# A decoder layer on one core: transposed scores by turns of two heads, and a reordered head of the attention

## The edit

In `scores_t` both bank halves of a unit are taken first, and then the four matmuls go by turns: half 0 and half 1 of one context chunk, then of the next. Batch 1's rank moves from step 3 into the head (VectorE's `row_dots(1)` ahead of `k_lo_of`, ScalarE's `spread_weights(1)`, TensorE's `spread_rows(1)`, into another bank), GpSimd's `residual_1` ahead of `split_q(0)` and its `split_q(1)` from group 2 to the start of group 1, batch 1's statistics from step 5 to step 2, and batch 1's `v_proj` from ahead of the first scores to behind step 0's. `SIDE` has another order, and two places issue fewer fillers.

```diff
@@ -54,11 +54,12 @@
 
 
 
-SIDE = {0: (("k0", 1),), 1: (("k0", 2),), 2: (("k0", 3), ("q0", 1)), 3: (("k1", 0), ("q0", 2)),
-        4: (("k1", 1), ("k1", 2)), 5: (("k1", 3),), 8: (("q0", 3),), 9: (("x1T", 1),), 10: (("q1", 0),), 14: (("q1s", 0),),
-        18: (("q1s", 1),)}
-
-FILLED = (6, 7, 8)
+SIDE = {0: (("k0", 1),), 1: (("k0", 2),), 2: (("k0", 3), ("k1", 0)), 3: (("q0", 1), ("k1", 1)), 4: (("q0", 2), ("k1", 2)),
+        5: (("k1", 3),), 6: (("x1T", 1),), 7: (("q1", 0),), 8: (("q0", 3),), 9: (("q1s", 0),), 14: (("q1s", 1),)}
+
+STATS_1 = 2
+
+FILLED = (6, 7)
 
 
 CHAIN = ("oT", "hT", "attn", "x2T", "router")
@@ -192,7 +193,7 @@
 
         k_bank = (ring[1][:, 0, :], ring[1][:, 1, :])
         v_bank, k_sel_bank = (ring[0][:, 0, :], o_bank[:, :]), ring[0][:, 1, :]
-        rank_bank = (e_bank[0], o_bank)
+        rank_bank = (e_bank[0], e_bank[2])
         x1T_bank, q_first, q_bank = e_bank[2], e_bank[0][:, 0:T], e_bank[1][:, 0:T]
 
         g_bank, u_bank = (ring[0][:, 0, :], ring[1][:, 0, :]), (ring[0][:, 1, :], ring[1][:, 1, :])
@@ -366,11 +367,13 @@
                 nc.gpsimd.tensor_tensor(q_lo[:, b, :], q_sb[:, b, :], q_hi[:, b, :].bitcast(F32), ALU.subtract).then_inc(q_lo_ready, 1)
 
             done = 0
+            residual_1()
             split_q(0)
             for g in range(B * SETS):
+                if g == 1:
+                    split_q(1)
                 max_parts(g)
                 if g == 0:
-                    residual_1()
                     power(1, TT).then_inc(rstd_ready, 1)
                     pool.wait_ge(rstd_ready, 1)
                     for t in range(TT, 2 * TT):
@@ -380,7 +383,6 @@
                 if g == 1:
                     residual_2()
                 if g == 2:
-                    split_q(1)
                     link(nc.gpsimd.memset(earlier8[:, :, :, :], 1.0))
                     nc.gpsimd.affine_select(out=earlier8[:, :, :, :], in_=earlier8[:, :, :, :], compare_op=ALU.is_gt, fill=0.0,
                                             base=0, pattern=[[0, TT], [1, EXPERTS], [-1, EXPERTS]],
@@ -568,18 +570,16 @@
             k_hi_of(1)
             v_of(0)
             copy_x1t(0)
+            spread_weights(1)
             q_first_hi()
             act.wait_ge(one_rows_ready, 1)
             k_band_of(0)
-            v_of(1)
             copy_q(0)
             for n in range(FIRST_EXPERT):
                 if n in (17, 25, 33):
                     copy_o((n - 17) // 8)
                 if unit_of(n) is not None:
                     exps(unit_of(n))
-                if n == 0:
-                    spread_weights(1)
                 for item in SIDE.get(n, ()):
                     if item[0] == "x1T":
                         copy_x1t(1)
@@ -587,6 +587,8 @@
                         copy_q(1)
                     else:
                         empty(item)
+                if n == 0:
+                    v_of(1)
                 if n == 37:
                     tanh_of(0)
                 for g in range(B * SETS):
@@ -732,10 +734,11 @@
                 last = nc.vector.tensor_scalar(x1[:, t, :], pre_ln[:, t, :], picked[:, t, 0:1], picked[:, t, 1:2],
                                                ALU.subtract, ALU.mult)
             last.then_inc(x1_ready, 1)
+            row_dots(1).then_inc(rw_dots, 1)
             k_lo_of(0)
             k_lo_of(1)
-            row_dots(1).then_inc(rw_dots, 1)
             q_first_band()
+            rank_rows(1)
 
             def chain_src(kind, b):
                 if b == 0:
@@ -875,9 +878,7 @@
                 dve.wait_ge(scores_full, n + 1)
                 nc.vector.tensor_reduce(neg_max[:, g, t, 2 * jp:2 * jp + 2], ring[n % 2][:, :, :], AX.X,
                                         ALU.max, negate=True).then_inc(maxima, 1)
-                if n == 3:
-                    rank_rows(1)
-                if n == 5:
+                if n == STATS_1:
                     dve.wait_ge(residual_ready, 1)
                     statistics_of(pre_ln, TT)
                     variance_of(TT)
@@ -1001,8 +1002,8 @@
                              stop=True).then_inc(q_full, 1)
             pe.wait_ge(k_lo_ready, 1)
             nc.tensor.matmul(k_sel_bank, low(0, 1), k_lo[:, 0, :], start=False, stop=True).then_inc(k_sel_full, 1)
+            spread_rows(1)
             q_proj_into(q_bank, 0).then_inc(q_full, 1)
-            v_proj(1, range(SC))
 
             def scores(n):
                 dst = ring[n % 2]
@@ -1033,7 +1034,7 @@
 
                 i = SLOT_OF[item]
                 if i == 0:
-                    pe.wait_ge(x1t_ready, 1)
+                    pe.wait_ge(rank_done, 2)
                 elif i == 1:
                     pe.wait_ge(q_band_ready, 1)
                 elif i == 2:
@@ -1053,15 +1054,17 @@
                 b, s = divmod(g, SETS)
                 if u % 4 == 0:
                     pe.wait_ge(slot_act, taken_by_act(("max", g)))
-                for half in range(2):
-                    dst = take_slot(("half", u, half))
-                    j = 2 * jp + half
-                    band = slice(BAND * j, BAND * j + BAND)
-                    for cc in range(2):
-                        c = 2 * cp + cc
-                        last = nc.tensor.matmul(dst[:, T * cc:T * cc + T], k_band[band, b, s, P * c:P * c + P],
+
+                dsts = [take_slot(("half", u, half)) for half in range(2)]
+                for cc in range(2):
+                    c = 2 * cp + cc
+                    for half in range(2):
+                        j = 2 * jp + half
+                        band = slice(BAND * j, BAND * j + BAND)
+                        last = nc.tensor.matmul(dsts[half][:, T * cc:T * cc + T], k_band[band, b, s, P * c:P * c + P],
                                                 q_max[band, g % 2, :], start=True, stop=True, tile_position=(band.start, 0))
-                    last.then_inc(slot_full, 1)
+                        if cc == 1:
+                            last.then_inc(slot_full, 1)
 
             def max_rows(g):
                 dst = take_slot(("max", g))
@@ -1126,7 +1129,7 @@
             def x2_transposed(b):
                 dst, full = chain_dst("x2T", b)
                 if b == 0:
-                    keep_busy(dst, 3)
+                    keep_busy(dst, 1)
                 if b == 1:
                     pe.wait_ge(attn_ready, 2)
                 pe.wait_ge(x2_ready, b + 1)
@@ -1208,10 +1211,8 @@
                     scores_t(unit_of(n))
                 for item in SIDE.get(n, ()):
                     side(n, item)
-                if n == 2:
-
-                    pe.wait_ge(v_ready, 2)
-                    spread_rows(1)
+                if n == 0:
+                    v_proj(1, range(SC))
                 if n == CHAIN_AT[0][2]:
 
                     attn_out(0)
@@ -1221,7 +1222,7 @@
                 if n in FILLED:
                     if n == FILLED[0]:
 
-                        pe.wait_ge(rank_done, 2)
+                        pe.wait_ge(v_ready, 2)
                     keep_busy(o_bank, 2)
                 if n == FIRST_EXPERT - 1:
                     for part in EARLY_UP[n]:
```

## What the kernel has to compute

```python
# 1: rows whose router value is in the upper half get the flipped row added
rw = einsum('bld,d->bl', x, router_w[0]) + router_b[0]
topk_value, topk_index = top_k(rw, ROUTER_K)             # 128 of 256
output = zeros_like(x).at[barange, topk_index].set(x[barange, l - 1 - topk_index])
x = layernorm(x + output)
# 2: cross attention with ctx_1024
q = einsum('btd,hdk->bhtk', x, Wq) + bq;  k, v alike from ctx
weights = softmax(einsum('bhtk,bhsk->bhts', q, k) / sqrt(8))
x = layernorm(x + einsum('bhts,bhsk->bhtk', weights, v).reshape(...) @ Wo + bo)
# 3: top 2 of 8 experts by sigmoid(x @ Wr.T + rb), and a shared expert
x = layernorm(x + shared(x) + sum_e cw[..., e] * expert_e(x))
```

## The kernel as it stood

| what | value |
|---|---|
| median of 3 runs | 121.72 us (121.69 to 121.74) |
| the profiled execution's own time | 121.73 us |
| its span | 120.0 us |
| PE busy | 112.8 us, 94% |
| DVE busy | 92.0 us, 77% |
| ACT busy | 73.7 us, 61% |
| POOL busy | 51.4 us, 43% |
| granted TensorE clock, mean | 0.998 of full speed |

### One profiled run, no edit

One profiled execution on the slowest core, in us unless ns is written; L12 is line 12 of the kernel. 1 busy time (PEld: TensorE's weight loads), 2 busy tenths in 40 slices (PEclk: granted clock), 3 DMA queues, 4 the chain that ended last, 5 costly groups with the idle time before them and its releaser, 6 DMA issues.

```text
span 120.0 us, 2690 instructions
## 1 busy us (share of the span) xinstructions
PE 112.8 (94%) x982; PEld 86.4 (72%) x982; DVE 92.0 (77%) x194; ACT 73.7 (61%) x161; POOL 51.4 (43%) x105
## 2 busy tenths in 40 slices
PE   5998999899999999999999999999999999999920
PEld 5976756685455654655566577999999999999920
DVE  6599599987888888988852357975996799965672
ACT  0866685586988978988767573445465524645200
POOL 7952033489798938669302000222433204422211
PEclk9999999999999999999999999999999999999999
DMA  1847698000000000000000000000000000100001
GB/s 39 257 142 267 193 428 343 3 0 0 3 8 0 0 0 5 0 0 5 0 0 0 5 0 0 0 0 5 0 0 0 3 0 8 44 0 0 5 0 44
DMA packets 2877, 5.43 MB, mean 45 GB/s; under 512 B 432, under 2 KB 2224, under 8 KB 2480
## 3 DMA queue, kind: packets, MB, share of 16 engines
q1 hardware_dynamic: 2000, 4.40, 10.6%
q10 hardware_dynamic: 864, 0.85, 2.1%
HBM read 4.99 MB, written 0.26 MB: 44 GB/s over the span
## 4 chain that ended last, share of the span: by engine, by line
PE 81%; issue 5%; DVE 5%; DMA 4%; ACT 1%; POOLq 1%; POOL 1%; DVEq 0%
PE ring L1162 21%; PE o_bank L1086 15%; PE e_bank L1179 11%; PE ring L1028 9%; PE e_bank L1062 7%; DMA x_sb<-x_rows_dram 4%; PE e_bank L945 2%; PE e_bank L1071 2%; PE e_bank L928 2%; PE o_bank L928 1%; PE e_bank L946 1%; PE e_bank L950 1%; PE e_bank L1074 1%; PE e_bank L1123 1%; PE e_bank L982 1%
## 5 line engine op out<-in xcount | busy, mean ns | idle before, releaser
L876 DVE TENSOR_REDUCE neg_max<-ring 128x2 f32<-128x1024 f32 x32 | 38.2, 1222 | 6.0 <-PE ring L1028 5.8
L514 ACT ACTIVATE probs<-e_bank 128x512 f32<-128x512 f32 x64 | 34.3, 596 | 8.6 <-PE e_bank L1062 8.0
L407 POOL TENSOR_TENSOR x<-x,scaled 128x256 f32<-128x256 f32 x14 | 10.4, 744 | 30.7 <-ACT scaled L558 17.8
L1086 PE MATMUL o_bank<-probs,v_aug 128*32 128x256 f32 x256 | 20.2, 391 | 0.0
L1062 PE MATMUL e_bank<-q_max,k_band 32*128 32x256 f32 x128 | 18.8, 325 | 0.3 <-ACT q_max L505 0.3
L1179 PE MATMUL e_bank<-wd_sb,ctx_sb 128*128 128x128 f32 x140 | 18.3, 274 | 0.0
L1179 PEld LDWEIGHTS e_bank<-wd_sb,ctx_sb 128*128 128x128 f32 x140 | 17.0, 191 | 0.0
L1028 PE MATMUL ring<-k_band,q_band 32*128 32x512 f32 x64 | 16.0, 494 | 0.0
L818 DVE SCALAR_TENSOR_TENSOR silu<-tanh_sb,ring 128x512 f32<-128x512 f32 x18 | 12.3, 684 | 4.7 <-ACT tanh_sb L542 4.4
L826 DVE TENSOR_TENSOR ctx_sb<-ring,silu 128x512 f32<-128x512 f32 x18 | 12.4, 691 | 3.6 <-PE e_bank L1179 3.2
L558 ACT ACTIVATE scaled<-e_bank,weight 128x128 f32<-128x128 f32 x24 | 7.5, 366 | 11.8 <-PE e_bank L1179 11.8
(11 more groups left out here) (172 smaller groups left out, 203.6 us busy)
## 6 DMA issues: line engine op xcount, KB each, us to landing
wg_sb<-w_gate_dram SPq DMA_DIRECT2D x1, 1152.0 KB, 5.0
wu_sb<-w_up_dram SPq DMA_DIRECT2D x1, 1152.0 KB, 8.6
wd_sb<-w_down_dram SPq DMA_DIRECT2D x1, 1152.0 KB, 10.9
ctx_sb<-ctx_t_dram ACTq DMA_DIRECT2D x2, 256.0 KB, 5.5
flip_sb<-x_flip_dram SPq DMA_DIRECT2D x2, 128.0 KB, 5.1
x_sb<-x_rows_dram ACTq DMA_DIRECT2D x1, 128.0 KB, 4.3
x_sb<-x_rows_dram SPq DMA_DIRECT2D x1, 128.0 KB, 5.2
out_dram<-x SPq DMA_DIRECT2D x1, 128.0 KB, 1.8
```

What stands on the lines that cost most here:

```text
L407: nc.gpsimd.tensor_tensor(x2_b, x2_b, scaled[:, m % 2, :], ALU.add).then_inc(added, 1)
L514: nc.scalar.activation(probs[:, w % 3, 2 * jp + half, :, :], src[:, :].rearrange("p (c t) -> p c t", c=2), ACT.Exp, scale=SCALE).then_inc( ...
L876: nc.vector.tensor_reduce(neg_max[:, g, t, 2 * jp:2 * jp + 2], ring[n % 2][:, :, :], AX.X, ALU.max, negate=True).then_inc(maxima, 1)
L1086: last = nc.tensor.matmul(o_bank[32 * j:32 * j + 32, 0:T], v_aug[:, b, 2 * cp + cc, 4 * I_OF[s] + j, :], probs[:, w % 3, j, cc, :], start= ...
```

## On the chip

The edit cost 2.5% of the run time.

The changed kernel takes 124.88 us (median of 4 runs, 124.78 to 125.04) against 121.73 us for the kernel before, measured beside it: a ratio of 1.0252 with a 95% interval of 1.0232 to 1.0272, so 3.15 us slower. The profiled execution's span is 123.0 us against 120.0 us.

A forecast was written before the change was run, and what follows sets the result against it. It took in-order TensorE, a little slower than VectorE, to set the pace between first scores and experts. 121.7 − 1.1 (head) − 1.3 (turns) − 0.6 (filler) = 118.7 us, range 117.2 to 120.5.

The forecast's parts named there:

- The step on the turns: Transposed scores: alternating the four matmuls cuts about 0.1 us a unit, 1.3 us counted, bounded by VectorE's 4.7 us idle time.
- its sentence on the slower side: Whole kernel: waiting for two banks at once and other stalls outweigh the turns, clock falls; about 122.5 us, chance 0.08.
- other stalls: In-order TensorE: transposing batch 1's x1 already at step 6, behind GpSimd, stalls it; part of the 122.5 us case.
- a falling clock: TensorE: with fewer fillers its clock falls; part of the slower case of about 122.5 us, chance 0.08.
- The head: Before and at the first scores: first reduction perhaps 0.2 us earlier, rank out of the loop, earlier batch 1 chain; 1.1 us.
- the rank leaving the loop: VectorE: batch 1's rank, two passes of 0.48 us at step 3, goes before the first reduction; about 0.9 us leaves.
- The filler ahead of the transposes of x2: Before x2's transposes: six filler records of 0.94 us become two, saving some 0.6 us if x2 is ready.

## Afterwards

### Why the prediction was wrong

It forecast 118.7 us, a gain of 3.0 us; the kernel became 3.15 us slower, 124.88 us.

**The main cause.** A unit is the transposed scores of two heads: four matmuls, two into each of two PSUM banks, which ScalarE empties by exp. The changed kernel waits for both banks before the first of the four. With only that wait moved ahead, and the matmuls in their old order, the kernel took 124.64 us against 121.70 us; with the turns as well (the matmuls of the two heads issued alternately), 124.70 us; with all the rest of the change but not this, 121.60 us. So the early wait costs 2.9 us and is the loss. The bank of the second half is emptied by the exp of the unit before. Formerly the first half, whose bank was already free, started 0.01 us after the scores of the step and ran beside them in the other bands. Now all four matmuls start 0.25 to 0.30 us later, when ScalarE is done, and TensorE holds everything behind them back as well. In the kernel before, only every other unit waited so in the middle of the attention, and only with its second half. Four steps in that stretch now take 5.60 us in place of 5.08, that is 0.13 us more a step; spread over all 32 units of the kernel the loss is 0.09 us each. ScalarE, whose exps set the wait, itself stood idle longer for the transposed scores: 10.7 us in the whole kernel, before 8.0 us.

The Trainium skill, "TensorEngine Tiling (Array Packing)", section "Key Properties", says that different tiles can load weights and multiply in parallel. The trace agrees: scores and transposed scores in separate bands were out of the way after 0.47 us together, and a unit alone took 0.43 us (62.55 to 62.98). That overlap is what was lost. Its section "PSUM Bottleneck" says that the emptying of PSUM may become the bottleneck behind tiled matmuls. In the changed kernel TensorE does wait in this way, for an exp of 595 ns. But over twelve steps in the middle of the attention ScalarE was busy 14.05 of 16.80 us, a smaller share than the 13.55 of 15.20 us before, and waited for TensorE in its turn: what cost the time is where the wait stands, and not the rate of the exps alone.

**The step on the turns failed twice.** The prediction held that matmuls in the same 32 rows follow one another and that alternating saves 0.1 us a unit, 1.3 us in all. The first half of this is borne out: in a unit that nothing disturbs, matmuls of one band start 0.22 us apart and those of two bands within 0.01 us. But the kernel before already ran so, as two pairs with one matmul of each head, although it issued them head by head; and with the early wait in both, the two orders differ by 0.06 us, less than the runs scatter. The figure was drawn from a mean of 325 ns beside 18.8 us of busy time for 128 matmuls, which shows that there is overlap, not that some is missing. And it said that units paced by ScalarE "gain nothing" from waiting for both banks. They lose: a wait in an in-order queue has a price for what could have run ahead of it, and this one measured 2.9 us. The prediction saw this wait, put it into its sentence on the slower side together with other stalls and a falling clock, and gave that side a chance of 0.08. The other stalls and the clock had no part in it that the runs show: without the early wait the change is as fast as the kernel before, and the granted clock was 0.989 to 0.999 after the change, 0.988 to 0.999 before.

**The head, forecast at −1.1 us, gave nothing.** Here two things moved: batch 1's rank (two passes of 0.48 us on VectorE) from step 3 to ahead of the first reduction, and batch 1's products with wv (1.05 us on TensorE) from ahead of the first scores to behind them. That the first reduction would start earlier was right (13.80 us, before 14.33), and so was the rank leaving the loop. But the prediction had opened with TensorE as the engine that sets the pace, and then counted 0.9 us of VectorE's time as gained. In the kernel before, the chain that ended last (followed back from the last instruction) runs through TensorE from 12.96 us to the k band at 22.27, and the rank at 19.19 isn't in it. And the wv products did not vanish from TensorE. Ahead of the scores they had covered a wait; now TensorE stands idle 0.23 us for the first k band and 0.17 us for the rank, and runs the products all the same, between the first and the second scores, where VectorE stood idle 1.00 us. Putting only these products back ahead of the first scores, in the kernel without the new transposed scores, brought it from 0.10 us below the kernel before (121.60 against 121.70) to 0.66 us below it (121.11 against 121.77), so about 0.6 us. The difference of two runs (new head with fewer fillers −0.1 us, fewer fillers alone −0.4 us) leaves the head as built, with its side products, at about +0.3 us, which is hardly clear of the scatter. How the other moves in it share in this was not tried one by one.

**The filler ahead of the transposes of x2, forecast at −0.6 us, was right in kind.** Cut alone it gave 0.40 us. The term took two thirds of the 0.94 us that the six records span; but what counts is the distance to the transposes behind them: from 64.79 to 65.56 us before, and from 65.15 to 65.48 us with the short filler, so 0.44 us.

So the sum should have been: +2.9 for the early wait, 0 for the turns, about +0.3 for the head, −0.4 for the filler: 124.5 us. The measured 124.88 us is 0.4 us above it; the intervals of the runs are as wide, and no run explains the rest.

### What to carry to other kernels

In an in-order engine take each buffer just ahead of the first instruction that writes it, not at the top of the block: the wait for the last buffer is otherwise paid by all work that had its buffer already, and by the overlap that this work had with the instructions ahead of it. Before crediting a new order with overlap, look in one undisturbed group of the trace whether the instructions overlap already. And work that is moved off the start of a loop lands somewhere in it: look at which engine stands idle at its new place, and whether the work covered a wait at its old one. Time freed on an engine that isn't on the chain that ends last is no gain.

### What was not expected of the hardware

Four matmuls of 32 rows and 256 columns in two bands ran as two pairs 0.22 us apart whether they were issued band by band or alternately, and the next instruction came 0.43 us after the first in both. In both orders a pair held one matmul of each band: issued band by band, the first matmul of the second band started before the second matmul of the first band, 0.01 us behind the first one (62.55 and 62.56 us, then 62.77 and 62.78). A wait on a semaphore did hold back what stood behind it: where the second band waited for its bank, the first band's two matmuls ran alone, at 48.00 and 48.22 us, and the second band's at 48.25 and 48.48.
